# Cross attention that mixes with transposed exponentials, and first scan steps placed one iteration earlier

### Which function is being tuned?

```python
# layer 0: linear attention with decay and a GELU MLP, then
x = _layernorm(x + cross_attention_0(x, ctx))     # 16 heads of 16, 77 keys
x = _layernorm(x + top1_of_8_experts(x))
# layer 1
x = _layernorm(x + selective_scan_block(x))       # 512 channels, 16 states, conv of 4 taps before it
x = _layernorm(x + cross_attention_1(x, ctx))
x = _layernorm(x + mlp(x))                        # 256 -> 1024 (gate, up) -> 1024 -> 1024 -> 256

# both cross attentions
scores = jnp.einsum('bhnd,bhsd->bhns', q, k) * SCALE
attn = jax.nn.softmax(scores, axis=-1)
out = jnp.einsum('bhns,bhsd->bhnd', attn, v)
out = jnp.transpose(out, (0, 2, 1, 3)).reshape(query.shape[0], query.shape[1], DIM)
return out @ W_out + b_out

# the scan block: what comes before the scan
xz = x @ in_proj_w.T;  x_branch, z_branch = jnp.split(xz, 2, axis=-1)
x_conv = jax.nn.silu(conv(x_branch))
x_dbl = x_conv @ x_proj_w.T
dt = jax.nn.softplus(dt_lr @ dt_proj_w.T + dt_proj_b)
# the scan: h = exp(dt * A) * h + dt * u * B;  y = sum over states of h * C
```

### What was edited?

The exponentials are transposed as they are. In the mixing product they are the stationary side and the values move, only the columns of the heads that a block of keys touches; the result has tokens on the partitions, DVE multiplies it by the reciprocal sums on the way out of the bank, and PE transposes it back, four 128 x 128 transposes a chunk, for ACT to move out with its bias. POOL's scaling is gone. The pairs of batch 0 go 4 and 4 into iterations 5 and 6 (the last one's down product and norm at the start of the next iteration). In iteration 7 POOL gathers chunk 0's rows at its start, and PE, ACT and DVE do chunk 0's transpose, x half of the input projection, convolution and SiLU in it. In the second stage the order of products around the attention is changed, and DVE and POOL have the states in other places between the rest.

```diff
             def mix_pe(self, pe, c, i):
                 for kd in range(KD):
                     for blk, n in enumerate(BLK):
                         g, pos = (kd, blk) if blk < 4 else (2, kd)
-                        last = pe.matmul(ps[:, kd * P:(kd + 1) * P], vz[0:n, kd, blk, :],
-                                         self.pt[0:n, g, pos * P:(pos + 1) * P], start=blk == 0, stop=blk == 4)
+                        h0, h1 = (0, HPT) if blk == 0 else (blk * P // KEYS, (blk * P + n - 1) // KEYS + 1)
+                        last = pe.matmul(ps[:, kd * P + h0 * DH:kd * P + h1 * DH], self.pt[0:n, g, pos * P:(pos + 1) * P],
+                                         vz[0:n, kd, blk, h0 * DH:h1 * DH], start=blk == 0, stop=blk == 4)
...
+            def mixed_dve(self, dve, c, i):
+                ps = self.ring.filled(dve, c, f"pv{i}")[:, 0:D].rearrange("p (h d) -> p h d", h=HEADS)
+                r = self.rs[:, i % 2, :].unsqueeze(2).to_broadcast([P, HEADS, DH])
+                self.ring.free(dve.tensor_tensor(self.oa(i).rearrange("p (h d) -> p h d", h=HEADS), ps, r, ALU.mult), f"pv{i}")
+                self.s["oa"].by(dve.drain())
+            def mixed_pe(self, pe, c):
+                self.s["oa"].wait(pe, c, TT)
+                ps = self.ring.acquire(pe, c, "oT")
+                for kd in range(KD):
+                    for i in range(TT):
+                        last = pe.transpose(ps[:, kd * CH + i * P:kd * CH + (i + 1) * P], self.oa(i)[:, kd * P:(kd + 1) * P], ident[:])
                 self.ring.full.by(last)
...
-            def scale_pool(self, pool, c, i):
-                for h in range(2):
-                    self.s["inv_sums"].wait(pool, c, 2 * i + h + 1)
...
-                    self.s["probs"].by(pool.tensor_tensor(out=v, in0=v, in1=r, op=ALU.mult))
...
# PE, second stage, one turn
                     query_1(c)
-                    if nxt:
-                        scan_begin(it + 1, Y.ring, c)
+                    if prev:
+                        hidden1(c - 1, c, 2)
                     keys_wait(c)
                     Y.scores_pe(pe, c, 0)
                     if scan:
                         spread(it, [3])
-                    if prev:
-                        hidden1(c - 1, c, 2)
-                    if scan:
-                        spread(it, [4])
-                    Y.turn_pe(pe, c, 0)
+                    if nxt:
+                        scan_begin(it + 1, Y.ring, c)
                     if prev:
                         hidden1(c - 1, c, 3)
+                    if scan:
+                        spread(it, [4])
+                    if nxt:
+                        inner(it + 1, Y.ring, c, "x", 0, [0])
+                    Y.turn_pe(pe, c, 0)
+                    if nxt:
+                        inner(it + 1, Y.ring, c, "x", 0, [1])
                     Y.mix_pe(pe, c, 0)
                     Y.scores_pe(pe, c, 1)
...
-                    if nxt:
-                        inner(it + 1, Y.ring, c, "x", 0)
...
                     Y.mix_pe(pe, c, 1)
-                    cross_out_1(c)
                     if prev:
                         hidden2(c - 1, c, 2)
+                    Y.mixed_pe(pe, c)
+                    if prev:
                         hidden2(c - 1, c, 3)
+                    cross_out_1(c)
...
# PE, the transition behind iteration 7
-                first_stage_over(pe)
-                scan_begin(0, pre_ring, 0)
+                pe.wait_ge(s_wb["m_xp"], 16)
+                x_proj(0, pre_ring, 0)
                 cross_begin(c)
-                pe.wait_ge(s_wb["m_in"], 16)
-                inner(0, pre_ring, 0, "x", 0)
                 query(c)
...
# PE, iteration 7 (nxt is false there)
+                    else:
+                        scan_begin(0, ring_e7, c)
+                    X.mixed_pe(pe, c)
...
+                    if not nxt:
+                        pe.wait_ge(s_wb["m_in"], 16)
+                        inner(0, ring_e7, c, "x", 0, [0])
...
# POOL, iteration 7
-                    X.scale_pool(pool, c, 0)
-                    X.scale_pool(pool, c, 1)
+                    if not nxt:
+                        pairs_stored(pool, PAIRS)
+                        gather(0)
...
# the pairs of batch 0
-                turn(NCH - 1, False, range(2 * EPI, PAIRS))
+                turn(NCH - 1, False, [], late=PAIRS - 1)
```

More of the change, by code:

```diff
@@ L62 @@
 EPW = KD * P
-EPI = 3
+EPI = 4
 PLACES = 4
@@ L1122, in turn @@
                     if scan:
-                        states(it, range(3, 5))
-                        project(it, 5)
-                    Y.scale_pool(pool, c, 0)
-                    if scan:
[L1127 to L1134, removed]
+                        states(it, range(3, 13))
+                        project(it, 13)
                     Y.ln_pool(pool, c, 1, eps=eps)
                     if scan:
-                        add_state(it, 11)
-                        states(it, range(12, 15))
+                        add_state(it, 13)
+                        states(it, range(14, 15))
                     if prev:
@@ L1144, in _ @@
                 c = NCH - 1
-                X.scale_pool(pool, c, 0)
+                first_stage_over(pool)
                 skip_term(0)
-                X.scale_pool(pool, c, 1)
                 gather(1)
                 gather_again(0, pos_r)
-                project(0, 0)
+                states(0, range(0, 1))
+                project(0, 1)
                 X.ln_pool(pool, c, 1)
-                add_state(0, 0)
-                states(0, range(1, 2))
-                project(0, 2)
+                add_state(0, 1)
+                states(0, range(2, 3))
+                project(0, 3)
                 scatter(c)
-                add_state(0, 2)
-                done = 3
-                for q, n in zip(range(PAIRS), (6, 7, 8, 9, 11, 12, 13, 14)):
+                add_state(0, 3)
+                done = 4
+                for q, n in zip(range(PAIRS), (7, 8, 9, 10, 12, 13, 14, 15)):
                     if n > done:
@@ L1319, in _, with turn @@
                 dve.wait_ge(s_decay, 1)
-                def turn(it, nxt, pairs):
+                def turn(it, nxt, pairs, late=None):
                     c = it - 1
                     linear_attention(it, 1)
+                    if late is not None:
+                        now, X.ring = X.ring, ring_e
+                        pair_moments(late, "3", c - 1, True)
+                        pair_norm(late, "3")
+                        X.ring = now
                     if nxt:
@@ L1326, in turn @@
                     linear_attention(it, 2)
+                    X.mixed_dve(dve, c, 0)
+                    X.mixed_dve(dve, c, 1)
                     linear_attention(it, 3)
-                    if pairs:
+                    if pairs or not nxt:
                         dve.wait_ge(s_sent, c * (TT * 16))
@@ L1347, in turn @@
                         pair_hidden(q, "2", c)
+                    if not nxt:
+                        scan_setup()
+                        conv(0, ring_e7, c)
                     ffn_out(it)
-                    if not pairs:
+                    for q in pairs[3:4]:
+                        pair_hidden(q, "3", c)
+                    if not pairs and nxt:
                         dve.wait_ge(s_sent, c * (TT * 16) + TT * 16)
@@ L1587, in _ @@
                 hidden(0)
-                states(0, range(6, 7))
+                states(0, range(7, 8))
                 moments(0)
                 hidden(1)
-                states(0, range(7, 8))
+                states(0, range(8, 9))
                 norm(0)
@@ L1594, in _ @@
                 hidden(2)
-                states(0, range(8, 9))
+                states(0, range(9, 10))
                 norm(1)
@@ L1598, in _ @@
                 hidden(3)
-                states(0, range(9, 10))
+                states(0, range(10, 11))
                 norm(2)
@@ L1602, in _ @@
                 conv(1, ring_tail, c)
-                states(0, range(10, 11))
+                states(0, range(11, 12))
                 norm(3)
                 hidden(4)
-                states(0, range(11, 12))
+                states(0, range(12, 13))
                 moments(4)
                 hidden(5)
-                states(0, range(12, 13))
+                states(0, range(13, 14))
                 norm(4)
@@ L1612, in _ @@
                 hidden(6)
-                states(0, range(13, 14))
+                states(0, range(14, 15))
                 norm(5)
                 split_bc(1, ring_tail, c)
+                hidden(7)
                 moments(6)
-                hidden(7)
-                states(0, range(14, 15))
+                states(0, range(15, NST))
                 norm(6)
                 moments(7)
-                states(0, range(15, NST))
                 norm(7)
@@ L1709, in fill, with x_moved, conv_in, conv_out @@
                         act.dma_start(rows_v[0, :, k * n:(k + 1) * n], zeros).then_inc(s_filled, 16)
```

(55 more changed lines are left out.)

316 lines of the change are left out of this document (157 added, 159 removed).

### Where does the old version spend its time?

How to read it: one execution, slowest core, us unless ns; L and a number is a source line. 1 busy time by engine, 2 the same in 40 slices (tenths; PEclk the granted TensorE clock), 3 DMA queues, 4 the chain that set the end, 5 groups by cost and what they waited for, 6 DMA issues and landing times. The chain is left out here.

```text
span 1877.6 us, 24988 instructions
## 1 busy us (share of the span) xinstructions
PE 1579.2 (84%) x7536; PEld 1335.3 (71%) x7536; DVE 1169.2 (62%) x2167; ACT 843.1 (45%) x1696; POOL 855.4 (46%) x630
## 2 busy tenths in 40 slices
PE   6999999989889765545789989899899898888887
PEld 5887887878777554434568767677677777777776
DVE  4465466464555467889778787886886887652100
ACT  2243333343333354454646656556466565533221
POOL 1112112112121147688696686775975866841000
PEclk9999999999999877867899999999999999999998
DMA  6502202232210124413410001001001001000000
GB/s 248 218 5 62 59 9 62 59 99 47 54 46 4 29 90 119 139 42 112 137 29 20 30 22 26 22 18 30 23 20 28 25 19 28 18 15 1 1 6 6
DMA packets 72250, 95.08 MB, mean 51 GB/s; under 512 B 38572, under 2 KB 51936, under 8 KB 68976
## 3 DMA queue, kind: packets, MB, share of 16 engines
q1 hardware_dynamic: 69008, 78.39, 14.8%
q10 hardware_dynamic: 864, 9.47, 1.2%
q0 software_dynamic: 2304, 6.32, 1.2%
HBM read 66.03 MB, written 28.11 MB: 50 GB/s over the span
## 5 line engine op out<-in xcount | busy, mean ns | idle before, releaser
L295 PE MATMUL psum<-h,sb_f_h 128*128 128x256 f32 x2048 | 467.2, 389 | 29.0 <-DVE xmlp_p L399 16.9
L295 PEld LDWEIGHTS psum<-h,sb_f_h 128*128 128x128 f32 x2048 | 397.4, 195 | 90.6 <-DVE xmlp_p L399 14.4
L1088 POOL TENSOR_TENSOR hc<-hs,cs 128x1024 f32<-128x1024 f32 x128 | 301.3, 2354 | 170.7 <-DVE hs L1432 156.9
L1432 DVE TENSOR_TENSOR_SCAN hs<-hs,h_carry,psum 128x256 f32<-128x256 f32 x512 | 340.7, 728 | 32.6 <-ACT hs L1830 17.9
L1093 POOL TENSOR_TENSOR y<-y,hc 128x1024 f32<-128x1024 f32 x128 | 302.1, 2360 | 26.8 <-issue 26.8
L1830 ACT ACTIVATE hs<-dt,sb_v_alog 128x256 f32<-128x256 f32 x512 | 216.1, 496 | 13.1 <-POOL hc L1088 9.3
L1861 ACT ACTIVATE h<-psum,sb_v_s 128x256 f32<-128x256 f32 x128 | 53.6, 470 | 288.8 <-PE psum L295 288.1
L1425 DVE TENSOR_TENSOR psum<-wdt,psum 128x1024 f32<-128x1024 f32 x128 | 156.6, 1223 | 17.5 <-PE psum L2318 7.0
L295 PE MATMUL psum<-xmlp_xT,sb_f_w 128*128 128x256 f32 x512 | 118.3, 393 | 9.3 <-ACTq L284 8.2
L295 PEld LDWEIGHTS psum<-xmlp_xT,sb_f_w 128*128 128x128 f32 x512 | 99.8, 197 | 26.7 <-ACT xmlp_xT L278 7.2
L427 POOL TENSOR_TENSOR xmoe_p<-xmoe_p,xmoe_rs 128x616 f32<-128x616 f32 x32 | 38.2, 1216 | 103.9 <-DVE xmoe_rs L409 103.9
(11 more groups left out here) (271 smaller groups left out, 2925.4 us busy)
## 6 DMA issues: line engine op xcount, KB each, us to landing
cs<-c_dram SPq DMA_DIRECT2D x64, 256.0 KB, 3.3
we<-in_e_W SPq DMA_DIRECT2D x32, 384.0 KB, 3.5
rows_dram<-we ACTq DMA_DIRECT2D x6, 1542.0 KB, 11.1
rows_dram<-we SPq DMA_DIRECT2D x8, 1156.5 KB, 8.3
sb_f_h<-in_f_h SPq DMA_DIRECT2D x16, 512.0 KB, 6.2
xg<-rows_dram SPq DMA_DIRECT2D x32, 128.5 KB, 2.9
rows_dram<-xo SPq DMA_DIRECT2D x32, 128.0 KB, 3.0
sb_f_w<-in_f_w SPq DMA_DIRECT2D x3, 1024.0 KB, 10.5
```

Of the source, the lines that this page charges most:

```text
L295: last = pe.matmul(ps[:, j * CH:(j + 1) * CH], w[:, k, m * P:(m + 1) * P], rhs[:, k, :], start=k == 0, stop=k == kt - 1)
L1088: SM["hc"].by(pool.tensor_tensor(out=hc[:], in0=hs[:, n % HS], in1=cs[:, k % 2, n % 2].unsqueeze(1).to_broadcast([P, KI, CH]), op=ALU.mult))
L1432: ins = dve.tensor_tensor_scan(h[:, j, :], h[:, j, :], b_n[:, j, :], h_carry[:, j, n:n + 1], ALU.mult, ALU.add)
```

### How fast was the old version?

| | before |
|---|---|
| time, median of 3 runs | 1868.04 us (1861.44 to 1872.97) |
| profiled execution, time / span | 1879.3 us / 1877.6 us |
| busy over the span: PE, DVE, ACT, POOL | 84%, 62%, 45%, 46% |
| stretch 640 to 720 us: PE, DVE, ACT, POOL busy; granted clock | 44.70, 55.12, 33.92, 31.29 us of 80; 0.73 |
| stretch 720 to 930 us | 119.89, 174.95, 108.74, 160.00 us of 210; 0.74 |
| stretch 930 to 1680 us (second stage) | 667.74, 576.83, 430.56, 536.87 us of 750; 0.97 |
| stretch 1680 to 1877.6 us (turn 8 and the end) | 172.19, 29.15, 44.89, 9.61 us of 197.6; 0.95 |

### What was expected?

PE was taken to set the pace where dense, busy 668 of 750 us in the second stage. Gains of 27 + 11 + 2 = 40 us, booked as 34, gave 1834 us, range 1808 to 1860.

### Did it help?

Run time went up by 2.5%.

The changed kernel takes 1918.64 us (median of 4 runs, 1914.48 to 1920.71), the kernel before 1870.51 us in the same comparison: a ratio of 1.025, 95% interval 1.0221 to 1.0278. It is slower by 48 us where 34 us faster was forecast.

What follows compares the result with a forecast made beforehand.

Steps and rivals of the forecast that it cites:

- its waits for POOL's scaling and for the centring would go: Second stage: PE's 27.4 us wait for scaling goes, 14.1 us for centring mostly; 27 us left after take-back.
- the narrow matmuls would give next to nothing: Mixing product: 20 narrower matmuls give at most 1.6 us a chunk; four transposes take 1.1 back.
- 2 us were booked for turn 8: End stretch: turn 8 has no scan beside its attention; 2 us gained for its scalings.
- the take-back: Second stage: new short waits for exponentials and the divided output take back a third, leaving 27 us.
- 27 + 2 = 29 us for the second stage and the end: Forecast gains: 27 us from PE's waits in the second stage, 2 us from turn 8's scalings.
- The chain-of-states rival: Second stage: the chain of states, not PE's waits, paces turns; part of the 1878 us case, no separate chance given.
- The prediction's strongest way to the slower side: States pace turns, four pairs stall PE in iterations 5 and 6, DVE reads stall new transposes: about 1878 us.
- The first stage was put at no change: First stage: dense on PE, so no change in time.
- The transition was forecast to give 11 us: Transition: both chains start some 15 us sooner, moved work takes back about 4 us in iteration 7; net 11 us.
- the chain of the route to the experts, forecast to gain 15 us as well: Transition: with earlier convolution and no scalings, the route's chain to the experts starts some 15 us sooner.
- The forecast had centring wait behind the convolution: Transition: the last chunk's centring waits behind chunk 0's convolution, which starts at 642.8 us.
- a sooner start of both chains taken as a sooner end: Transition: scan's and route's chains starting some 15 us sooner counted as net 11 us saved.

### Why was the prediction wrong?

The forecast was 1834 us, 34 us faster than before; measured were 1918.64 us against 1870.51 us. "A turn" is the median of turns 2 to 6 of the second stage, 126.6 us before and 130.2 us after.

**The main cause is one slot of the bank ring.** PE's products take the banks of a ring of four in a fixed order. The change adds one slot to a second-stage turn's ring (the transposed mixture, between the attention's hidden products) and drops an empty one behind the transposed MLP input to keep the length. That puts the first gate product into the very bank that the MLP output of the chunk before still holds. VectorE frees that bank only after the last state's scan and a norm, so PE waits 4.9 us in a turn with its input ready since 4.2 us. With the empty slot moved back there from the ring's end and nothing else changed, the kernel took 1888.76 instead of 1918.64 us: 29.9 us of the 48. A turn fell from 130.2 to 126.3 us, turn 7 by 5.1 us, turn 8 with the end by 4.5 us. The Trainium skill, Perfetto Trace Analysis, section Matmuls, says that independent matmul groups should rotate through different banks so that one's evacuation overlaps the next one's matmuls; the run agrees, with the addition that here the reader's place in VectorE's order decides how far apart two users must stand.

**What the prediction had right.** It said that PE paces the second stage and that its waits for POOL's scaling and for the centring would go: 27.4 us went to 0, and 14.1 to 2.3 us. In the turn from 976 us on, PE stands 8 us earlier at the second mixing product than before (46.6 instead of 54.6 us after the query product, for the same hidden products). It said that the narrow matmuls would give next to nothing because of their weight loads: 20 of them take 2.3 instead of 2.4 to 2.5 us. Its count was off without harm: a chunk has 40 of these matmuls (320 over eight chunks), 32 of them narrower, not 20. And 2 us were booked for turn 8, where 4.3 came (168.3 instead of 172.5 us to the end).

**The step that failed in the second stage** was the take-back: "New short waits for exponentials and for the divided output will take back a third". They took back more than all. Behind the mixing product PE waited, in one turn, 3.3 us at the new transposes, 2.7 us at the step-size product and 4.9 us at the gate product, 10.9 us in all, while 0.8, 1.5 and 1.2 us of older waits there went; so the 8 us were spent and 2.2 us more by the gate product (90.1 instead of 87.9 us after the query product). The first and the last of the three are VectorE's fixed order and not the length of a dependency, and the middle one is so in part. The division stood behind a 1.2 + 2.7 us state behind the convolution, the split of the scan's B and C rows, which the step-size product waits for, behind another state and a norm, the bank's norm behind the last state's scan. With the division alone moved ahead of that state the first wait vanished, but a turn fell only to 129.6 us and the kernel to 1910.14 us, since PE then waited longer at the other two (5.9 and 3.9 us) and its matmuls there ran slower. With the slot, the division and the split all moved, a turn took 122.9 us, and the kernel 1871.67 us, level with before. The wait at the step-size product stayed at 3.2 us even so: there VectorE waited 3.4 us for GpSimd's step of a norm, behind a state's product in GpSimd's order. From turn 1 to the end that kernel is 27.1 us faster than the kernel before, where the prediction had 27 + 2 = 29 us for the second stage and the end. That the sums are so close is luck: 33.8 us of gain from turn 2 on, 8.7 of them in turn 8 and the end where 2 were booked, less 6.7 us lost in turn 1, where the prediction saw nothing. What the runs do show is that the order of VectorE and of the banks withheld the gain of the second stage; whether the kernel before would gain by such moves too was not tried. The Trainium skill, PSUM — Partial Sum Buffer, section Engine vs sequencer instructions, calls the queues of ScalarE, VectorE and GpSimd strict FIFO; the run that moved one division ahead of one state, and so was rid of a 3.3 us wait a turn, agrees.

**The clock was left out.** The forecast priced a wait by its length. In the turn from 976 us on the granted clock was 0.50, TensorE's lower level of 1.2 GHz, for 13.7 us, against 6.8 us in the same turn before. The 32 hidden matmuls behind the 3.3 us wait took 8.15 instead of 7.1 us. At the step-size product, the transposes behind it and the 64 gate and up matmuls the excess is 0.6, 0.5 and 1.3 us (15.5 instead of 14.2 us), so in this turn 10.9 us of new waits went with 3.5 us of slower matmuls. The 1.3 us are not the price of the 4.9 us wait: the clock had gone down at 1059.2 us, inside the step-size product that PE had waited 2.7 us for, and the 4.9 us wait began at 1061.6. With the slot put back and a wait of 0.8 us the clock fell at the same product and the 64 matmuls took 15.8 us in each of turns 2 to 6, where the changed kernel has 15.5 to 17.0 us; in the kernel before they took 14.2 us in three of these turns and 15.8 in two.

**The chain-of-states rival is out.** The prediction's strongest way to the slower side was that states pace the turns. It also named a stall at the new transposes, which came true, and waits in iterations 5 and 6 for their four pairs of expert tiles, and gave 1878 us. As the pace of the changed kernel's turns the chain is refuted: one bank slot moved, with every engine's work in the same order, took 3.9 us off a turn, and the three changes of order together 7.3 us, without a single operation less. Iterations 5 and 6 did get longer, by 16.1 us together, with 11.8 instead of 6.4 us of PE's waits in the pairs' products, and iteration 7, which gave up its two pairs and took in chunk 0's first steps, shorter by 5.8 us.

**The first stage was put at no change, and cost 2.4 us an iteration.** In its iterations before, PE's waits hold none for POOL's scaling, so there was nothing to win. With the old mixing and the next chunk's key product in its old place, an iteration took 70.3 us; with the new mixing and that old place 73.4 us; with the old mixing and the new place 72.7 us; with both new 72.9 us. So the new mixing costs 3.1 us there: 0.65 us of transposes, 1.2 us until ScalarE has moved their result out, 0.7 and 0.5 us of waits for VectorE, which has the divisions on top. The key product's new place hides the 1.2 and the 0.5 us, at the price of 0.4 and 0.8 us of waits at the key product and at the logits, half a microsecond in all. It adds up to 15.6 us up to the last chunk's query product, 9.7 of them by the end of iteration 4: the kernel with only the slot put back reached that product at 659.8 us, the one with old mixing and old place as well at 644.2 us. The whole kernel with nothing undone but the key product's place took 1928.34 us, 9.7 us more than the changed one, of which the half microsecond an iteration explains less than half; the rest is open.

**The transition was forecast to give 11 us and gave none.** The chain of the scan did start sooner, nearly by the 15 us forecast: its first state's product moved from 33.8 to 19.9 us behind the last chunk's query product. But the chain of the route to the experts, forecast to gain 15 us as well, gained 5: the attention's output product moved from 41.4 to 36.3 us, ScalarE's first work on the gathered rows from 79.6 to 74.8 us. The forecast had centring wait behind the convolution for all of its 7 us; in fact the scores were late as well: with the convolution gone VectorE waits 3.9 us for them, and centring starts at 5.2 instead of 8.2 us. Another 4 us went to the new mixing itself, whose divisions stand behind the first state: with the old mixing the output product came at 32.5 us. From there both chains run interleaved in VectorE's fixed order, and the last expert pair's norm lies at 168.2 us instead of 165.5. With the mixing undone and the slot put back, the transition still took 196.6 us, against 195.3 before, and iterations 5 to 7 took 267.9 us, against 263.3. Starting the route 9 us sooner thus did not end the transition sooner, and moving pairs and chunk 0's first steps brought nothing where 11 us were booked. That step of the forecast, a sooner start of both chains taken as a sooner end, failed; what sets the end stays open. Whether the 6 us more are a cost of it stays open, since kernels with the same first stage differ by 3 to 4 us in each of these two stretches, and the two parts of the move were not tried apart.

**The mixing itself is nearly even.** In the changed order of products, with the slot right, the new mixing gives 1888.76 us and the old one, with the key product in its old place, 1891.85 us: 15.6 us lost up to the last chunk's query product and 19.9 us gained from turn 1 on. But a turn of that kernel with the old mixing takes 129.7 us where the kernel before took 126.6, so the rest of the change costs the old mixing 3.1 us a turn; against the kernel before the new mixing with the slot right gains only 0.3 us a turn (126.3). What stays open is turn 1, which takes 119.1 instead of 112.2 us. It has 14.0 us of waiting at the new transposes, but these are not the cause: with the old mixing turn 1 takes 121.6 us, and neither the slot (119.1) nor all three repairs (118.9) changed it. So the cause lies elsewhere in the change, and no run took that apart.

### What carries over to other kernels?

When a slot is added to a ring of banks and another is dropped to keep its length, list for every product who frees the bank that it gets, and where that release stands in the reader's program order; a bank that belongs to unrelated late work is a dependency that no data flow shows. When an added step runs through an engine with a fixed order, move it ahead of the long independent work in that order, and expect one repaired wait to reappear in part at the next until all of them are repaired. Take a shorter latency only to the stage in which something waits for it: in the same order of products the new mixing gained 3.4 us a turn where PE waited for the old one, and cost 3.1 us an iteration where it did not.

### What did the runs show of the hardware that was not expected?

The 64 matmuls behind a 4.9 us wait took 15.5 us, and behind a 0.8 us wait 15.8 us: in both the granted clock had fallen to 0.50 in a product ahead of that wait. A matmul that moves 32 to 48 columns of float32 took about as long as one of 128 (20 in 2.3 against 2.4 to 2.5 us), with weight loads of 192 ns at the median between them. Taking 75 us of work from POOL, with what it cost elsewhere, was worth little: the kernel that gave POOL its scaling back, with the slot and the key product in their old places, was only 3.1 us slower than the one with the new mixing and the slot.
